# Two subtractions of the attention maxima on GpSimd, the expert normalization on ScalarE, and another form of the normalization ahead of attention

## The chip, the cores and the metric

The kernel runs on one core of one Trainium2 chip. Its engines work side by side, each through its own instructions in order: TensorE (PE; its weight loads are shown apart as PEld), VectorE (DVE), ScalarE (ACT), GpSimd (POOL) and SyncE (SP), whose queue starts the DMA transfers. An instruction may wait for semaphores, and what stands behind it on its engine then waits too. The metric is the device time of one execution in microseconds (us).

## The reference

The input is four images of 64 x 64 positions with 128 channels. Layer 0 is a convolution and state-space block; its result has the shape of the input. Layer 1 works on the 4096 positions of each image as tokens, eight heads of 16:

```python
t = t + attention(ln(t))            # causal, softmax over the keys, then w_proj
t = t + experts(ln(t))              # router over 8 experts, best 2, shares that sum to one
ln(v) = (v - mean(v)) / sqrt(var(v) + 1e-5)     # over the 128 channels
```

## The kernel before

The program is a row of stages with a barrier between them: `conv_front`, `state_scan`, `conv_back`, `attention`, `experts`. The change touches the last three.

**conv_back** takes one image after the other. GpSimd adds the four scan directions of the next image (`add_directions`, three instructions over 4096 columns, lines 1000 and 1003), while VectorE finishes the present one: 32 tiles of 128 tokens are normalized into `xn_tok` (line 1248), turned by TensorE, copied, and multiplied into queries, keys and values.

**attention** handles eight units (four images, two groups of four heads). A unit has 144 steps; a step is one block of 128 keys against 512 queries, and the eight query blocks of a unit take 4, 8, 12 ... 32 steps, so they end at steps 4, 12, 24, 40, 60, 84, 112 and 144. In each step TensorE computes the scores of the next step into a ring of three PSUM buffers, ScalarE takes the exponential from the ring into `weights` (`weigh`, line 1603), and TensorE sums values by these weights. The same ring carries scores that are computed ahead only for their maxima, which VectorE reduces (`maximum`, line 1656). Once all maxima of a later query block are there, they have to become three float16 rows that are appended to its queries:

- VectorE reduces and negates (`negate_maxima`, line 1663), TensorE turns them (`turn_maxima`, line 1558);
- ScalarE writes the first part (`first_part`, line 1616), one step after the turn;
- VectorE subtracts it (`after_first_part`, line 1669), two steps after;
- ScalarE writes the second part (`second_part`, line 1620), three steps after, behind its two exponentials of that step;
- VectorE writes the third part (`third_part`, line 1674), four steps after; SP stores the rows and loads them back (`move_maxima`).

By `TURN_STEPS` this is done at steps 20, 43, 70, 101, 105, 112, 124 and 139 of a unit, called turn 1 to turn 8 below. A prologue does it for the first four query blocks.

When a query block has ended, its sums are inverted and spread: ScalarE copies the block out (line 1610), SP moves the sums, VectorE inverts them (`invert`, line 1680, at steps 7, 15, 23, 33, 43, 63, 87 and 115; the first of them for the last block of the unit before), SP stores and broadcasts them (lines 1423 and 1427), and GpSimd multiplies (line 1649). This one instruction per query block is all that GpSimd has to do in attention before the change.

**experts** takes 32 blocks of 512 tokens, one ahead: while the products of block n are weighed (`weigh`, line 1959) tile by tile on VectorE and summed on GpSimd (lines 1870, 1873, 1876), block n+1 is normalized (`normalise`, line 1905), turned (line 1799) and routed. The order on VectorE is written out:

```python
norm(n + 1, 1 - i)
weigh(n, i, 0)
weigh(n, i, 1)
normalise(n + 1, 1 - i)
weigh(n, i, 2)
weigh(n, i, 3)
choose(n + 1, 1 - i)
shares(n + 1, 1 - i)
```

TensorE has the products of tile 2 in front of the turn of block n+1, and those of tile 3 behind it.

Of the kernel before, what the change touches and what calls it, by code (L numbers as in the profile page):

```python
# [27 lines left out]
P = 128  # L28
# [930 lines left out]
def conv_back(nc, x, w, c, d, scan_out, gate, left, tokens, q_parts, k_parts, k_ones, values):  # L959


    with ExitStack() as ctx:
# [239 lines left out]
        def _(dve):  # L1202
# [4 lines left out]
            for b in range(IMAGES):  # L1207
# [35 lines left out]
                for g in range(CHUNKS + 2):  # L1243
                    if g < CHUNKS:
                        dve.wait_ge(xn_turned, first + max(g - 1, 0))
                        for t in range(BLOCK_TILES):
                            n = g * BLOCK_TILES + t
                            last = nc.vector.tensor_scalar(xn_tok[:, g % 2, t * P:(t + 1) * P], t_tok[:, n, :], moments[:, n, 0:1],
                                                           t_rstd[:, n:n + 1], ALU.subtract, ALU.mult)
                        last.then_inc(xn_done, 1)  # L1250
# [73 lines left out]
def attention(nc, c, c16, d, q_parts, k_parts, k_ones, values, maxima, shares, attended):  # L1324
# [5 lines left out]
    with ExitStack() as ctx:  # L1330
# [8 lines left out]
        m_rest, m_row = sb("m_rest", [TOP, P]), sb("m_row", [TOP, PARTS, P], F16)  # L1339
# [5 lines left out]
                 "m_hi_done m_rest_done m_mid_done m_lo_done m_stored m_loaded o_copied sums_loaded inverted rows_stored inverse_loaded scaled o_stored").split()  # L1345
        (ones_loaded, kv_loaded, q_loaded, scored, weighed, summed, max_scored, maxed, negated, turned,
         m_hi_done, m_rest_done, m_mid_done, m_lo_done, m_stored, m_loaded, o_copied, sums_loaded, inverted, rows_stored, inverse_loaded, scaled, o_stored) = map(sem, names)
# [22 lines left out]
        def target(u, k):  # L1370

            return u * QBLOCKS + (AHEAD + k)
# [97 lines left out]
        def _(pe):  # L1470
# [84 lines left out]
            def turn_maxima(number):  # L1555
                pe.wait_ge(negated, number + 1)
                at_least(pe, m_rest_done, number)
# [34 lines left out]
        def _(act):  # L1592
# [19 lines left out]
            def first_part(number):  # L1612
# [3 lines left out]
                nc.scalar.activation(m_row[:, 0, :], ps_x[0:TOP, 0:P], ACT.Copy, scale=1.0 / ONES).then_inc(m_hi_done, 1)  # L1616

# [23 lines left out]
        @block.gpsimd  # L1641
        def _(pool):

            with pool.Fori(0, UNITS * QBLOCKS // 2) as pair:
                for i in range(2):
                    n = pair * 2 + i
                    pool.wait_ge(inverse_loaded, n * INVERSE_COUNT + INVERSE_COUNT)
                    pool.wait_ge(o_stored, n * 16)
                    nc.gpsimd.tensor_tensor(o_out[:, :], o_sb[:, i, :], inverse[:, :], ALU.mult).then_inc(scaled, 1)  # L1649

        @block.vector
        def _(dve):
# [12 lines left out]

            def after_first_part(number):
                dve.wait_ge(m_hi_done, number + 1)
                at_least(dve, m_lo_done, number)
                nc.vector.scalar_tensor_tensor(out=m_rest[:, :], in0=ps_x[0:TOP, 0:P], scalar=1.0 / ONES, in1=m_row[:, 0, :],
                                               op0=ALU.mult, op1=ALU.subtract).then_inc(m_rest_done, 1)  # L1670

            def third_part(number):
                dve.wait_ge(m_mid_done, number + 1)
                nc.vector.tensor_tensor(m_row[:, 2, :], m_rest[:, :], m_row[:, 1, :], ALU.subtract).then_inc(m_lo_done, 1)
# [15 lines left out]
            for m, j, kk, p, t in PROLOGUE_ITEMS:  # L1690
# [27 lines left out]
def experts(nc, w, c, c16, bias16, attended, tokens, out):  # L1718
# [3 lines left out]
    with ExitStack() as ctx:  # L1722
# [6 lines left out]
        log_var, rstd, eps = sb("log_var", [P, BLOCK_TILES]), sb("rstd", [P, BLOCK_TILES]), sb("eps", [P, 1])  # L1729
        tile_by = lambda name, n, dt=F32: sb(name, [P, BLOCK_TILES, n], dt)  # L1730
# [11 lines left out]
        names = ("ready att_loaded tok_loaded projected added stats_done moments_done log_done rstd_done xn_done xn_turned xn_copied "  # L1742
# [352 lines left out]
```

## Time and profile before

| what | value |
|---|---|
| three runs, median | 8143.56 us (8138.03 to 8144.89) |
| profiled execution, its own time | 8137.17 us |
| its span, first to last instruction | 8135.4 us |
| PE busy | 6962.9 us (86%) |
| DVE busy | 7060.6 us (87%) |
| ACT busy | 5192.2 us (64%) |
| POOL busy | 3763.8 us (46%) |
| mean granted TensorE clock | 0.964 of full speed |

The busy shares are means over stages with different limits, so they have to be read stage by stage. Times of rows are microseconds from the start of the span. The idle time in square brackets is that of the engine just before the instruction, with what ended it.

### The profile page before, as it was taken

The numbers are of one execution on the slowest core, as the hardware profiler recorded it, in microseconds if no ns is written. First come the engines' busy times: TensorE is split into PE (matmuls) and PEld (weight loads), VectorE is DVE, ScalarE is ACT, GpSimd is POOL, SyncE is SP. The second block draws the span as 40 slices with busy tenths as digits, with TensorE's granted clock in tenths as the row PEclk, the third lists the DMA queues.
The fourth block names the chain that finished last, engine by engine and source line by source line (L and its number), as shares of the span: only waits on it lengthen the run. The fifth ranks groups of instructions, "written<-read, shape, count | busy, mean of one in ns | idle before, by whom it ended". The sixth has DMA issues, their size and how long they took to land. (4 is left out here: it accounts for less than half of the span.)

```text
span 8135.4 us, 139253 instructions
## 1 busy us (share of the span) xinstructions
PE 6962.9 (86%) x42272; PEld 2625.0 (32%) x42304; DVE 7060.6 (87%) x7044; ACT 5192.2 (64%) x7895; POOL 3763.8 (46%) x2654
## 2 busy tenths in 40 slices
PE   6768888888888888888856599999999999999777
PEld 2223333333333333333323223232222223222344
DVE  5549999999999999999956698989888898988688
ACT  3346666666666666666645288888888888888300
POOL 0019999999999999999922000000000000000266
PEclk9989999999999999999977699999999999999999
DMA  3336566656656666655666210110101010100122
GB/s 117 107 129 205 198 205 206 202 202 205 205 198 206 206 201 203 206 204 199 207 225 220 82 31 26 31 32 21 36 20 37 14 37 24 34 26 26 48 67 68
DMA packets 541493, 999.76 MB, mean 123 GB/s; under 512 B 87210, under 2 KB 315946, under 8 KB 540106
## 3 DMA queue, kind: packets, MB, share of 16 engines
q1 hardware_dynamic: 541148, 994.86, 36.9%
q8 instruction: 253, 4.15, 0.2%
q14 instruction: 92, 0.75, 0.0%
HBM read 837.33 MB, written 157.25 MB: 122 GB/s over the span
## 5 line engine op out<-in xcount | busy, mean ns | idle before, releaser
L1656 DVE TENSOR_REDUCE at_top<-at_ring 128x2 f32<-128x1024 f32 (+2 forms) x2384 | 2610.6, 1129 | 348.4 <-PE at_ring L1479 216.0
L1603 ACT ACTIVATE at_weights<-at_ring,d 128x1024 f32<-128x1024 f32 (+3 forms) x2304 | 2386.8, 1042 | 509.0 <-PE at_ring L1502 304.1
L923 DVE TENSOR_TENSOR_SCAN ss_h<-ss_ps_decay,ss_carry,ss_drive 128x1024 f32<-128x1024 f32 x1025 | 2408.5, 2350 | 95.0 <-POOL ss_drive L854 57.1
L854 POOL TENSOR_TENSOR ss_drive<-ss_b_sb,ss_dx 128x1024 f32<-128x1024 f32 x1027 | 2420.2, 2357 | 0.1
L769 ACT ACTIVATE ss_ps_decay<-ss_delta,d 128x512 f32 (+1 forms) x2053 | 1399.0, 682 | 1071.8 <-DVE ss_h L923 1071.8
L620 PE MATMUL ss_ps_y<-ss_hc,c 128*128 128x512 f32 x4104 | 1988.8, 599 | 105.8 <-POOL ss_hc L886 105.8
L1649 POOL TENSOR_TENSOR at_o_out<-at_o_sb,at_inverse 128x512 f32<-128x512 f32 x64 | 81.4, 1272 | 3117.8 <-DMA at_inverse<-shares 3117.8
L1550 PE MATMUL at_ps_o<-at_weights,at_v_sb 128*32 128x256 f32 (+2 forms) x16896 | 1368.2, 396 | 14.8 <-ACT at_weights L1603 14.0
L932 DVE TENSOR_TENSOR ss_hc<-ss_h,ss_ps_c 128x832 f32<-128x832 f32 x1025 | 1046.9, 1021 | 41.2
L1489 PE MATMUL at_ring<-at_k_sb,at_q_sb 48*128 48x512 f16 (+3 forms) x4768 | 903.8, 377 | 173.2 <-DVE at_top L1656 47.5
L620 PEld LDWEIGHTS ss_ps_y<-ss_hc,c 128*128 128x128 f32 x4104 | 757.5, 189 | 852.6 <-issue 382.5
L1502 PE MATMUL at_ring<-at_q_sb,at_k_sb 51*128 51x512 f16 (+3 forms) x4612 | 867.0, 373 | 62.1 <-DVE at_top L1656 56.3
L608 PE MATMUL ss_ps_c<-ss_bc,c 96*128 (+1 forms) x2052 | 618.1, 382 | 281.7 <-DVE ss_hc L932 281.1
L886 POOL TENSOR_TENSOR ss_hc<-ss_h,ss_c_sb 128x192 f32<-128x192 f32 x1025 | 608.9, 594 | 250.9 <-PE ss_ps_y L620 179.6
L1502 PEld LDWEIGHTS at_ring<-at_q_sb,at_k_sb 51*128 51x128 f16 x4612 | 221.3, 92 | 1003.2 <-DVE at_top L1656 551.2
L1550 PEld LDWEIGHTS at_ps_o<-at_weights,at_v_sb 128*32 128x32 f32 x16896 | 334.1, 108 | 480.0 <-issue 393.4
L608 PEld LDWEIGHTS ss_ps_c<-ss_bc,c 96*128 96x128 bf16 x2052 | 153.1, 97 | 991.0 <-DVE ss_hc L932 808.8
L1489 PEld LDWEIGHTS at_ring<-at_k_sb,at_q_sb 48*128 48x128 f16 x4768 | 231.8, 94 | 603.5 <-ACT at_weights L1603 418.5
L1815 PE MATMUL ex_ps_e<-w,ex_xn_ch 128*128 128x512 f32 x512 | 266.7, 603 | 54.8 <-DVE ex_product L1959 53.0
L1479 PE MATMUL at_ring<-c 64*128 64x128 bf16 x4232 | 294.3, 219 | 0.0
L1870 POOL TENSOR_TENSOR ex_half<-ex_product 128x512 f32<-128x512 f32 x128 | 162.2, 1267 | 183.1 <-DVE ex_product L1959 183.1
L889 POOL MEMSET ss_carry<- 128x32 f32 x1 | 0.1, 125 | 500.8 <-POOLq L209 500.8
(208 smaller groups left out, 6409.9 us busy)
## 6 DMA issues: line engine op xcount, KB each, us to landing
ss_b_sb<-b_rows SPq DMA_DIRECT2D x1031, 512.0 KB, 3.7
ss_c_sb<-b_rows SPq DMA_DIRECT2D x1028, 96.0 KB, 3.4
ss_x_in<-scan_in SPq DMA_DIRECT2D x66, 512.0 KB, 4.7
scan_in<-cf_dir SPq DMA_DIRECT2D x16, 2048.0 KB, 11.6
scan_out<-ss_y_sb SPq DMA_DIRECT2D x64, 512.0 KB, 4.7
cb_y<-scan_out SPq DMA_DIRECT2D x16, 2048.0 KB, 12.6
ex_att<-attended SPq DMA_DIRECT2D x68, 256.0 KB, 2.8
at_v_sb<-values SPq DMA_DIRECT2D x65, 256.0 KB, 2.9
```

Of the source, the lines that this page charges most:

```text
L608: last = nc.tensor.matmul(ps_c[:, i * BANK:(i + 1) * BANK], select[:, n * P:(n + 1) * P], bc[:, ds(half(q) + i * BANK, BANK)], start=True, ...
L620: nc.tensor.matmul(ps_y[:, bank(i)], ident, hc[:, n % KEPT, bank(i)], start=False, stop=(n == STATES - 1)).then_inc(summed, 1)
L769: nc.scalar.activation(ps_decay[:, at:at + BANK], delta[:, ds(half(q) + i * BANK, BANK)], ACT.Exp, scale=neg_a[:, ds(direction(q) * STATES ...
L854: nc.gpsimd.tensor_tensor(drive[:, n % RING, :], b_sb[:, n % RING, :], dx[:, ds(half(q), STEP)], ALU.mult).then_inc(driven, 1)
L886: nc.gpsimd.tensor_tensor(hc[:, n % KEPT, DVE_SHARE:STEP], h[:, n % KEPT, DVE_SHARE:STEP], c_sb[:, n % RING, :], ALU.mult).then_inc(share_ ...
L923: nc.vector.tensor_tensor_scan(h[:, n % KEPT, :], decay_of(n), drive[:, n % RING, :], initial=carry[:, ds(((q % SCAN_CHUNKS + SCAN_CHUNKS ...
L932: nc.vector.tensor_tensor(hc[:, n % KEPT, 0:DVE_SHARE], h[:, n % KEPT, 0:DVE_SHARE], ps_c[:, 0:DVE_SHARE], ALU.mult).then_inc(multiplied, 1)
L1489: last = nc.tensor.matmul(outs[e], q_sb[rows, j, p, t * P:(t + 1) * P], k_sb[rows, r, p, kk * BANK:kk * BANK + width], start=True, stop=no ...
L1502: last = nc.tensor.matmul(outs[e], k_sb[rows, r, p, y * P:(y + 1) * P], q_sb[rows, i, p, off:BANK], start=True, stop=not diag)
L1550: last = nc.tensor.matmul(ps_o[h * SLOT:(h + 1) * SLOT, first:end], v_sb[:, r, y, h * SLOT:(h + 1) * SLOT], weights[:, x % 2, h // 2, h % ...
L1603: nc.scalar.activation(weights[:, x % 2, p, :, off:BANK], ring[place][:, :].rearrange("p (e q) -> p e q", q=BANK)[:, :, off:BANK], ACT.Exp ...
L1656: nc.vector.reduce_max(top[:, :, p, t, kk], ring[slot][:, :].rearrange("p (e q) -> p e q", q=BANK)[:, :, 0:width], AX.X).then_inc(maxed, 1)
```

## The change

**In conv_back** the tile is normalized by `scalar_tensor_tensor`: the mean is still a scalar per partition, the inverse deviation is a second tensor operand, broadcast over 128 columns.

**In attention** the two subtractions move from VectorE to GpSimd. GpSimd can't read PSUM, so ScalarE writes a copy of all turned maxima, `m_all`, right behind its first part. The second part stays where it was on ScalarE. GpSimd's program is now written out: within a query block it does both subtractions of each turn that falls into the block's steps, and `scale_block` of that query block comes after them.

**In experts** VectorE computes only `offset` (minus mean times inverse deviation, four columns), and ScalarE normalizes the four tiles with a bias and a scale per partition. A load of the activation table is written at the start of the stage.

```diff
-                            last = nc.vector.tensor_scalar(xn_tok[:, g % 2, t * P:(t + 1) * P], t_tok[:, n, :], moments[:, n, 0:1],
-                                                           t_rstd[:, n:n + 1], ALU.subtract, ALU.mult)
+                            last = nc.vector.scalar_tensor_tensor(out=xn_tok[:, g % 2, t * P:(t + 1) * P], in0=t_tok[:, n, :],
+                                                                  scalar=moments[:, n, 0:1], in1=t_rstd[:, n:n + 1].to_broadcast([P, P]),
+                                                                  op0=ALU.subtract, op1=ALU.mult)
...
             def turn_maxima(number):
                 pe.wait_ge(negated, number + 1)
-                at_least(pe, m_rest_done, number)
+                at_least(pe, m_hi_done, number)
+                at_least(pe, m_all_done, number)
...
                 nc.scalar.activation(m_row[:, 0, :], ps_x[0:TOP, 0:P], ACT.Copy, scale=1.0 / ONES).then_inc(m_hi_done, 1)
+                at_least(act, m_rest_done, number)
+                nc.scalar.activation(m_all[:, :], ps_x[0:TOP, 0:P], ACT.Copy, scale=1.0 / ONES).then_inc(m_all_done, 1)
...
         @block.gpsimd
         def _(pool):
-
-            with pool.Fori(0, UNITS * QBLOCKS // 2) as pair:
-                for i in range(2):
-                    n = pair * 2 + i
-                    pool.wait_ge(inverse_loaded, n * INVERSE_COUNT + INVERSE_COUNT)
-                    pool.wait_ge(o_stored, n * 16)
-                    nc.gpsimd.tensor_tensor(o_out[:, :], o_sb[:, i, :], inverse[:, :], ALU.mult).then_inc(scaled, 1)
+            def rest_of_first(number):
+                pool.wait_ge(m_hi_done, number + 1)
+                pool.wait_ge(m_all_done, number + 1)
+                at_least(pool, m_lo_done, number)
+                nc.gpsimd.tensor_tensor(m_rest[:, :], m_all[:, :], m_row[:, 0, :], ALU.subtract).then_inc(m_rest_done, 1)
+
+            def third_part(number):
+                pool.wait_ge(m_mid_done, number + 1)
+                at_least(pool, m_stored, number * 16)
+                nc.gpsimd.tensor_tensor(m_row[:, 2, :], m_rest[:, :], m_row[:, 1, :], ALU.subtract).then_inc(m_lo_done, 1)
+
+            def scale_block(n):
+                pool.wait_ge(inverse_loaded, n * INVERSE_COUNT + INVERSE_COUNT)
+                at_least(pool, o_stored, n * 16)
+                nc.gpsimd.tensor_tensor(o_out[:, :], o_sb[:, n % 2, :], inverse[:, :], ALU.mult).then_inc(scaled, 1)
+
+            for k in range(AHEAD):
+                rest_of_first(k)
+                third_part(k)
+            for u in range(UNITS):
+                for i in range(QBLOCKS):
+                    for x in range(STEPS[i], STEPS[i + 1]):
+                        for k, _ in turned_in(x):
+                            rest_of_first(target(u, k))
+                            third_part(target(u, k))
+                    scale_block(block_of(u, i))
...
                     negate_maxima(m + 1, j, j)
-                    after_first_part(j)
-                    third_part(j)
...
-                        for k, _ in turned_in(x - 2):
-                            after_first_part(target(u, k))
-                        for k, _ in turned_in(x - 4):
-                            third_part(target(u, k))
...
                 nc.scalar.activation(rstd[:, :], log_var[:, :], ACT.Exp, scale=-0.5).then_inc(rstd_done, 1)
+                act.wait_ge(offset_done, n + 1)
+                act.wait_ge(rstd_done, n + 1)
+                act.wait_ge(xn_turned, n)
+                for t in range(BLOCK_TILES):
+                    last = nc.scalar.activation(xn_tok[:, tile_cols(t)], t_sb[:, i, tile_cols(t)], ACT.Identity, bias=offset[:, t:t + 1],
+                                                scale=rstd[:, t:t + 1])
+                last.then_inc(xn_done, 1)
...
             act.wait_ge(ready, 2)
+            nc.scalar.preload_act_table_set("natural_log_exp_and_others")
...
                 dve.wait_ge(moments_done, n * BLOCK_TILES + BLOCK_TILES)
-                dve.wait_ge(xn_turned, n)
-                for t in range(BLOCK_TILES):
-                    last = nc.vector.tensor_scalar(xn_tok[:, tile_cols(t)], t_sb[:, i, tile_cols(t)], moments[:, t, 0:1], rstd[:, t:t + 1],
-                                                   ALU.subtract, ALU.mult)
-                last.then_inc(xn_done, 1)
+                dve.wait_ge(xn_done, n)
+                nc.vector.scalar_tensor_tensor(out=offset[:, :], in0=moments[:, :, 0], scalar=-1.0, in1=rstd[:, :],
+                                               op0=ALU.mult, op1=ALU.mult).then_inc(offset_done, 1)
```

## Rows read from the trace of the kernel before

**Rows 1.** Window of attention behind its prologue: stretch, length, busy by engine, PEclk, DMA.

```profile
4652.00:7612.00 2960.00, 2758.10 (x30272) 878.34 (x30272) 2572.08 (x2560) 2426.39 (x2496) 81.40 (x64) 0.98 0.10 28
```

**Rows 2.** Waits of PE in that stretch: in total, times, longest (us).

```profile
PE at_ring L1502 <- DVE at_top L1656: 56.3, 184, 0.7
PE at_ring L1489 <- ACT at_weights L1603: 43.0, 102, 2.0
```

**Rows 3.** Timeline at turn 1, in the first unit and the last: start, length, engine, line.

```profile
4714.09 0.31 ACT L1620 ACTIVATE at_m_row<-at_m_rest 16x128 f16<-16x128 f32 x1 [0.30 <-DVE at_m_rest L1669]
4716.25 0.23 DVE L1680 RECIPROCAL at_share<-at_sums 128x16 f32<-128x16 f32 x1
4721.38 1.27 POOL L1649 TENSOR_TENSOR at_o_out<-at_o_sb,at_inverse 128x512 f32<-128x512 f32 x1 [18.74 <-DMA at_inverse<-shares]
...
7291.59 0.31 ACT L1620 ACTIVATE at_m_row<-at_m_rest 16x128 f16<-16x128 f32 x1 [0.30 <-DVE at_m_rest L1669]
7298.84 1.27 POOL L1649 TENSOR_TENSOR at_o_out<-at_o_sb,at_inverse 128x512 f32<-128x512 f32 x1 [18.94 <-DMA at_inverse<-shares]
```

**Rows 4.** Timeline at turn 6, in the first unit and the last.

```profile
4951.33 0.29 ACT L1620 ACTIVATE at_m_row<-at_m_rest 16x128 f16<-16x128 f32 x1
4958.27 1.28 POOL L1649 TENSOR_TENSOR at_o_out<-at_o_sb,at_inverse 128x512 f32<-128x512 f32 x1 [71.02 <-DMA at_inverse<-shares]
...
7529.78 0.29 ACT L1620 ACTIVATE at_m_row<-at_m_rest 16x128 f16<-16x128 f32 x1
7536.70 1.27 POOL L1649 TENSOR_TENSOR at_o_out<-at_o_sb,at_inverse 128x512 f32<-128x512 f32 x1 [72.17 <-DMA at_inverse<-shares]
```

**Rows 5.** Timeline at turn 2, in the first unit.

```profile
4772.40 1.27 POOL L1649 TENSOR_TENSOR at_o_out<-at_o_sb,at_inverse 128x512 f32<-128x512 f32 x1 [24.07 <-DMA at_inverse<-shares]
4772.99 0.29 ACT L1620 ACTIVATE at_m_row<-at_m_rest 16x128 f16<-16x128 f32 x1
```

**Rows 6.** Groups by form on POOL in experts: count, busy, mean ns, idle before.

```profile
L1876 POOL TENSOR_TENSOR ex_mixed<-ex_quarter 128x128 f32<-128x128 f32 x121 | 55.4, 458 | 9.5
```

**Rows 7.** Windows around a slow stretch of TensorE's clock within attention.

```profile
5048.00:5053.00 5.00, 3.64 (x38) 1.04 (x36) 5.00 (x5) 3.47 (x6) 1.28 (x1) 0.99 0.23 78
5053.00:5060.00 7.00, 6.74 (x41) 1.27 (x41) 5.08 (x5) 3.59 (x5) 0.00 (x0) 0.52 0.28 78
5060.00:5064.00 4.00, 3.88 (x42) 1.20 (x44) 3.79 (x5) 3.70 (x4) 0.00 (x0) 1.00 0.02 4
```

**Rows 8.** Timeline of DVE in the prologue of attention.

```profile
4559.62 0.28 DVE L1669 SCALAR_TENSOR_TENSOR at_m_rest<-at_ps_x,at_m_row 16x128 f32<-16x128 f32 x1 [0.77 <-ACT at_m_row L1616]
...
4589.75 0.28 DVE L1669 SCALAR_TENSOR_TENSOR at_m_rest<-at_ps_x,at_m_row 16x128 f32<-16x128 f32 x1 [14.06 <-ACT at_m_row L1616]
```

**Rows 9.** Timeline of one block of experts, DVE and POOL.

```profile
7795.63 1.27 POOL L1870 TENSOR_TENSOR ex_half<-ex_product 128x512 f32<-128x512 f32 x1 [4.74 <-DVE ex_product L1959]
7796.60 2.94 DVE L1905 TENSOR_SCALAR ex_xn_tok<-ex_t_sb,ex_moments,ex_rstd 128x128 f32<-128x128 f32 x4
7802.44 1.23 DVE L1959 TENSOR_TENSOR ex_product<-ex_ps_e,ex_mix 128x1024 f32<-128x1024 f32 x1 [1.77 <-PE ex_ps_e L1816]
7803.74 1.28 POOL L1870 TENSOR_TENSOR ex_half<-ex_product 128x512 f32<-128x512 f32 x1 [0.39 <-DVE ex_product L1959]
7805.10 0.74 POOL L1873 TENSOR_TENSOR ex_quarter<-ex_half 128x256 f32<-128x256 f32 x1
7805.29 0.59 DVE L1936 TENSOR_TENSOR ex_is_first<-ex_order,ex_index_f 128x32 f32<-128x32 f32 x1
```

**Rows 10.** ScalarE with a scale and a bias per partition: groups by form, in conv_back.

```profile
L1160 ACT ACTIVATE cb_y<-cb_y,w 128x512 f32<-128x512 f32 x32 | 25.7, 802 | 1.5 <-DVE cb_y L1217 1.0
```

**Rows 11.** The normalization in conv_back by its line, and the timeline beside it.

```profile
L1248 DVE TENSOR_SCALAR cb_xn_tok<-cb_t_tok,cb_moments,cb_t_rstd x128: 333/340/11008, 4182.9 to 4518.4; 128x128 f32<-128x128 f32 x128
...
4182.89 19.13 DVE L1248 TENSOR_SCALAR cb_xn_tok<-cb_t_tok,cb_moments,cb_t_rstd 128x128 f32<-128x128 f32 x2 [1.99 <-issue]
4191.09 10.85 POOL L1003 TENSOR_TENSOR cb_y<-cb_y 128x4096 f32<-128x4096 f32 x1
```

More of the change, by code:

```diff
@@ L1338, in attention @@
         top, neg = sb("top", [P, SIDES, PAIRS, BLOCK_TILES, QBLOCKS]), sb("neg", [P, TOP])
-        m_rest, m_row = sb("m_rest", [TOP, P]), sb("m_row", [TOP, PARTS, P], F16)
+        m_all, m_rest, m_row = sb("m_all", [TOP, P]), sb("m_rest", [TOP, P]), sb("m_row", [TOP, PARTS, P], F16)
         o_sb, inverse, o_out = sb("o_sb", [P, 2, BANK]), sb("inverse", [P, BANK]), sb("o_out", [P, BANK])
@@ L1344, in attention @@
         names = ("ones_loaded kv_loaded q_loaded scored weighed summed max_scored maxed negated turned "
-                 "m_hi_done m_rest_done m_mid_done m_lo_done m_stored m_loaded o_copied sums_loaded inverted rows_stored inverse_loaded scaled o_stored").split()
+                 "m_all_done m_hi_done m_rest_done m_mid_done m_lo_done m_stored m_loaded o_copied sums_loaded inverted rows_stored inverse_loaded scaled o_stored").split()
         (ones_loaded, kv_loaded, q_loaded, scored, weighed, summed, max_scored, maxed, negated, turned,
-         m_hi_done, m_rest_done, m_mid_done, m_lo_done, m_stored, m_loaded, o_copied, sums_loaded, inverted, rows_stored, inverse_loaded, scaled, o_stored) = map(sem, names)
+         m_all_done, m_hi_done, m_rest_done, m_mid_done, m_lo_done, m_stored, m_loaded, o_copied, sums_loaded, inverted, rows_stored, inverse_loaded, scaled, o_stored) = map(sem, names)
         block = ctx.enter_context(nc.Block())
@@ L1664, in negate_maxima @@
                                         negate=True).then_inc(negated, 1)
[L1666 to L1674, printed above, removed]
             def invert(n):
@@ L1729, in experts @@
         log_var, rstd, eps = sb("log_var", [P, BLOCK_TILES]), sb("rstd", [P, BLOCK_TILES]), sb("eps", [P, 1])
+        offset = sb("offset", [P, BLOCK_TILES])
         tile_by = lambda name, n, dt=F32: sb(name, [P, BLOCK_TILES, n], dt)
@@ L1741, in experts @@
         ps_e = [pb(f"ps_e{i}", 2 * BANK) for i in range(2)]
-        names = ("ready att_loaded tok_loaded projected added stats_done moments_done log_done rstd_done xn_done xn_turned xn_copied "
+        names = ("ready att_loaded tok_loaded projected added stats_done moments_done log_done rstd_done offset_done xn_done xn_turned xn_copied "
                  "routed logits_done best_done index_done small second_done gap_done ratio_done mix_done expert_done product_done halved quartered "
                  "tile_mixed out_done").split()
-        (ready, att_loaded, tok_loaded, projected, added, stats_done, moments_done, log_done, rstd_done, xn_done, xn_turned, xn_copied,
+        (ready, att_loaded, tok_loaded, projected, added, stats_done, moments_done, log_done, rstd_done, offset_done, xn_done, xn_turned, xn_copied,
          routed, logits_done, best_done, index_done, small, second_done, gap_done, ratio_done, mix_done, expert_done, product_done, halved, quartered,
@@ L1840, in front @@
                 act.wait_ge(log_done, n + 1)
+                act.wait_ge(offset_done, n)
                 act.wait_ge(xn_done, n)
                 nc.scalar.activation(rstd[:, :], log_var[:, :], ACT.Exp, scale=-0.5).then_inc(rstd_done, 1)
+                act.wait_ge(offset_done, n + 1)
[5 more added lines that the diff above has]
+                last.then_inc(xn_done, 1)
                 act.wait_ge(xn_turned, n + 1)
```

## Prediction

> **What bounds the kernel now.** I read the stages one after the other, since each has its own limit. In the stretch of attention behind its prologue TensorE is busy for 2758 of 2960 us, VectorE for 2572 and ScalarE for 2426, while GpSimd has 81 us of work [rows 1]. So it looks as if GpSimd had room for everything. But the chain of waits shows how closely the other three are coupled: TensorE waits only 43.0 us for ScalarE and 56.3 us for VectorE, in hundreds of waits of under 1 us, the longest 2.0 us [rows 2]. The ring has three buffers, so a delay of ScalarE that is longer than a few steps of the ring is a delay of TensorE, and so of the end. What matters is therefore not how much work GpSimd has, but when it gets to it. In experts VectorE's written order sets the pace, with GpSimd close behind it: between the third tile's sums and the fourth's GpSimd is idle for just 0.39 us [rows 9].
>
> **The maxima: where GpSimd stands when ScalarE needs it.** GpSimd works in order. Its new program does the subtractions of a turn in the query block whose steps hold the turn, behind the `scale_block` of every block before. Turn 1 (step 20) lies in the block of steps 12 to 23, so it stands behind the scaling of the block that ended at step 12, and that waits for an inversion that VectorE does at step 23. ScalarE, however, needs the first subtraction for its second part at the end of step 23. The timeline of before shows both moments: ScalarE writes the second part at 4714.09, VectorE inverts at 4716.25, and after the two trips through DRAM GpSimd scales from 4721.38 to 4722.65 [rows 3]. Only then can the subtraction start; ScalarE would stand still for 4722.65 - 4714.09 = 8.56 us. In the last unit it is 7300.11 - 7291.59 = 8.52 us. The eight units add up to 70.5 us (8.5 to 9.4 each, first and last shown).
>
> Turn 6 (step 112) is the same case: it is the first thing of the last block and stands behind the scaling of the block that has just ended, inverted at step 115, while the second part is due at the end of step 115. 4959.55 - 4951.33 = 8.22 us in the first unit, 8.19 us in the last [rows 4], 68.9 us over the eight. Turn 2 (step 43) stands behind a scaling that ends at 4773.67, 0.68 us after ScalarE's second part at 4772.99 [rows 5]; 7.7 us over the eight. For the other five turns of a unit the scaling ahead of them is done long before ScalarE asks. Sum of the lateness: 147 us.
>
> To this comes the subtraction itself. The trace has none on GpSimd of 16 x 128; the nearest is 128 x 128, 0.46 us [rows 6], with about 0.1 us for the handing over, an estimate. 24 x 0.55 = 13 us. Below it is bounded by VectorE's 0.28 us for the same subtraction [rows 8] (7 us), above by GpSimd's 0.74 us for twice the columns [rows 9] (18 us).
>
> What is queued behind ScalarE's wait: the two exponentials of the next step, the copy of the finished block, everything. TensorE fills what the ring has free and then waits for `weighed`; VectorE runs dry after it. VectorE reaches the inversion all the same, because the maxima ahead of it in that step need only buffers that ScalarE has already freed, so this is a stall and no deadlock. Some of it comes back: VectorE no longer has the subtraction (0.28 us) ahead of the inversion, and after a stall it is no longer behind TensorE, which it otherwise makes wait (56.3 us in all [rows 2]). I take 0.75 us for each of the 16 long stalls, -12 us; bounds 0 and one maximum (about 1.2 us) with the subtraction, -24 us.
>
> **TensorE's clock.** Around 5048 to 5053 TensorE was busy for 3.64 of 5 us, and then had a stretch of 7 us in which the granted clock was 0.52, about the lower of its two levels, 1.2 GHz; there 41 matmuls took 7 us, and 42 took 4 us behind it at 1.00 [rows 7]. A stall of 8 us is emptier than those 5 us, so I expect a slow stretch after each. It costs 7 x (1 - 5.9/10.5) = 3.1 us if it falls wholly behind the stall, nothing if within. I take 2 us for 16 stalls, 32 us; bounds 0 and 50 us.
>
> **What the change gives back in attention.** In the prologue VectorE stood for 14.06 us at its subtraction, because ScalarE's first part waited for the store of the rows before, with the next 24 maxima behind it. That goes: VectorE goes on with the next maxima, for whose buffers TensorE had been waiting. With the subtraction itself 14.3 us, and at the prologue's first and third block 0.77 + 0.28 = 1.05 us each [rows 8]; for the three third parts, which wait in the same way, I take 0.6 us each, an estimate: -18 us; bounds -14 and -20. In the units VectorE loses 128 subtractions of 0.28 us, 36 us, and ScalarE gains 64 copies of 16 x 128, of about 0.3 us as its second part [rows 3], 19 us. Most of both lies beside TensorE's work. I take -10 us; bounds -36 and +19.
>
> **Experts.** The four instructions of `normalise` take 2.94 us, from 7796.60 [rows 9], and the turn waits for them. Now VectorE issues `offset` at 7796.60, with two inputs from SBUF, and GpSimd is in its first sum until 7796.90. The last row of that group shows what this means: `is_first`, 128 x 32 from two SBUF tensors, took 0.59 us and ended at 7805.88, right behind GpSimd's instruction, 7805.84 [rows 9]. So `offset` is done at about 7797.0. Then ScalarE normalizes. It has no such instruction of 128 columns; of 512 columns it takes 0.80 us [rows 10], so four take between 1.2 us (a quarter of the columns, with a fixed part) and 3.2 us; I take 0.4 us each, 1.7 us with the tail. The turn can start at 7798.7 instead of 7799.5, 0.85 us earlier, and with it the products of tile 3, for which VectorE waits 1.77 us [rows 9]. But GpSimd had only 0.39 us of idle time ahead of the fourth tile's sums, and `is_first` has to get past them, as the row shows. So at most about 0.35 us of each block comes out: 32 x 0.35 = -11 us. Bounds: -27 us if GpSimd's order lets VectorE through, +20 us if the four activations take 3.2 us. The table load lies in ScalarE's wait at the start.
>
> **conv_back.** A normalization normally takes 0.340 us, but two of the first took 19.13 us together, in an image in which GpSimd adds scan directions; the second ended at 4202.02, just behind GpSimd's instruction, 4201.94 [rows 11]. That is 18.4 us too much, in three of four images, up to 55 us that TensorE and ScalarE wait for. The new form has two SBUF inputs, as `is_first` has, which waited for GpSimd in the same way [rows 9]. So I take 0. By the Trainium skill, page "GPSIMD Engine Reference", section "8. Key points", GpSimd and VectorE share SBUF interfaces, in contention with VectorE instructions in a two-port mode or with two SBUF inputs; by that rule the time here does not move, and rows 9 agree for the second kind. [...]
>
> **Sum.** 8137.2 + 147 + 13 - 12 + 32 - 18 - 10 - 11 + 0 = 8278 us against the profiled execution. The median of the runs is 6 us above that execution, so I forecast 8284 us, 1.7% slower.
>
> **Rivals.**
> *ScalarE's stall doesn't count* (faster). If the lateness were absorbed, by an order on GpSimd that differs from the one I read or by slack in the ring, what remains is -18 - 10 - 11: 8104 us on the median's scale. It decides where a stall is shorter than what ScalarE can be late, and the longest wait of TensorE for ScalarE, 2.0 us [rows 2], against 8 us speaks against it. 4 in 100.
> *The new form escapes GpSimd in conv_back.* The stalls in attention stay, and about 50 of the 55 us go: 8234 us. For it speaks that `is_first` is another instruction; against it, that it reads the same way. 12 in 100.
> *The offsets are large.* Short stalls, no slow clock and every gain at its bound: 147 + 7 - 24 - 20 - 36 - 27 = +47, which with the freed form gets within 0.2% (16 us, about what a measurement of this kernel can tell from no change). 3 in 100.
>
> **How the numbers follow.** My forecast has 81 in 100. All costs at their upper bounds would be 8137 + 147 + 18 + 50 - 14 + 19 + 20 + 6 = 8383 us; they don't meet. The range from 8205 to 8330 takes in the second rival and most of the clock's bounds and leaves out some 15 in 100. Faster 0.04, same 0.03, slower 0.93.
>
> **What would show it.** Right: ScalarE's second part waits for GpSimd's subtraction some 9 us at turns 1 and 6 and 1 to 2 us at turn 2, 24 waits, 150 us and more; idle time of TensorE behind ScalarE in the same places, with slow clock after it. VectorE's 14 us gap in the prologue is gone. In experts the time from block to block shrinks by a few tenths of a microsecond. The normalization in conv_back still has instructions of 8 to 11 us. Wrong: if GpSimd has subtracted before ScalarE asks, the first term falls; if the 128 instructions of conv_back all take about 0.3 us, the zero there falls.

## The result and the profile after the change

| kernel | median us | runs | ratio to before, 95% interval |
|---|---|---|---|
| before | 8144.23 | 4 (8138.03 to 8147.18) | |
| after | 8301.15 | 4 (8289.81 to 8302.10) | 1.0196 [1.0183, 1.0209] |

The change makes the kernel 2.0% slower, and the interval is clear of 1. The profiled execution took 8302.1 us, with a span of 8300.3 us against 8135.4 us: 164.9 us to be found. I cut both spans at three marks that both traces have: the first negated maxima of the prologue, the last ones, and the last scaling on GpSimd.

| stretch | before, us | after, us | difference |
|---|---|---|---|
| up to the first negated maxima (conv_back and all ahead of it) | 4558.67 | 4556.31 | -2.4 |
| from there to the last negated maxima of the prologue | 90.95 | 76.06 | -14.9 |
| from there to the last scaling (the eight units) | 2960.4 | 3152.7 | +192.4 |
| from there to the end (experts) | 525.4 | 515.2 | -10.2 |

Only the units lose, and they lose more than the whole. The chain of waits after the change, in the stretch of the units (us in total, times, longest), answers to [rows 2]:

```profile
PE at_ring L1490 <- ACT at_weights L1605: 184.8, 120, 8.8
ACT at_m_row L1624 <- POOL at_m_rest L1651: 149.7, 25, 9.1
...
PE at_ring L1503 <- DVE at_top L1679: 51.7, 179, 0.7
```

The first two rows matter. ScalarE's second part waits for GpSimd's subtraction, 149.7 us in all, where before it waited at turn 1 alone, for VectorE's, 0.30 us each time [rows 3]; and TensorE's wait for ScalarE grew from 43.0 us to 184.8 us, its longest from 2.0 us to 8.8 us. What TensorE waits for VectorE stayed as it was, 51.7 us for 56.3. The window over all eight units, answering to [rows 1]:

```profile
4634.00:7787.00 3153.00, 2810.27 (x30278) 879.63 (x30274) 2554.86 (x2432) 2434.18 (x2561) 134.03 (x194) 0.95 0.09 26
```

VectorE and ScalarE have about as much work as before in a stretch that is 193 us longer. TensorE is busy for 52 us more with about the same number of matmuls, and the granted clock has gone from 0.98 to 0.95. GpSimd is still idle for 96% of the stretch. The place is seen at turn 1 of unit 1, first ScalarE, then GpSimd, in the timeline of the changed kernel (start, length, line):

```profile
4694.31 0.25 ACT L1618 ACTIVATE at_m_row<-at_ps_x 16x128 f16<-16x128 f32 x1
4694.47 0.25 ACT L1620 ACTIVATE at_m_all<-at_ps_x 16x128 f32<-16x128 f32 x1
...
4698.03 0.47 ACT L1605 ACTIVATE at_weights<-at_ring,d 128x256 f32<-128x256 f32 x1 [0.97 <-PE at_ring L1480]
4707.63 0.31 ACT L1624 ACTIVATE at_m_row<-at_m_rest 16x128 f16<-16x128 f32 x1 [9.12 <-POOL at_m_rest L1651]
```

```profile
4705.96 1.26 POOL L1661 TENSOR_TENSOR at_o_out<-at_o_sb,at_inverse 128x512 f32<-128x512 f32 x1 [18.78 <-DMA at_inverse<-shares]
4707.18 0.42 POOL L1651 TENSOR_TENSOR at_m_rest<-at_m_all,at_m_row 16x128 f32<-16x128 f32 x1
4708.02 0.42 POOL L1656 TENSOR_TENSOR at_m_row<-at_m_rest,at_m_row 16x128 f16<-16x128 f32 x1 [0.42 <-ACT at_m_row L1624]
```

Both inputs of the subtraction, the first part and the copy of all maxima, were there at 4694.72. GpSimd was idle until 4705.96, but its next instruction was the scaling of another query block, whose factors were still on their way through DRAM. The subtraction came behind it, 12.5 us after its inputs were there, and ScalarE stood for 9.12 us. By ScalarE's timeline the waits of the eight units add up as follows: turn 1 72.2 us (8.93 to 9.12 each), turn 6 67.1 us (8.35 to 8.45 each), turn 2 9.8 us (0.83 to 2.17). That is 149.1 us in 24 waits, and the other five turns have none.

The stall is not the whole price. TensorE's timeline at turn 1 of a later unit:

```profile
5088.84 0.64 PE L1551 MATMUL at_ps_o<-at_weights,at_v_sb 128*32 128x256 f32 x8
...
5091.54 0.39 PE L1503 MATMUL at_ring<-at_q_sb,at_k_sb 51*128 51x512 f16 x2 [0.17 <-DVE at_top L1679]
5100.74 0.61 PE L1490 MATMUL at_ring<-at_k_sb,at_q_sb 48*128 48x512 f16 x2 [8.81 <-ACT at_weights L1605]
5101.14 0.63 PE L1503 MATMUL at_ring<-at_q_sb,at_k_sb 51*128 51x512 f16 x2
...
5102.75 1.08 PE L1551 MATMUL at_ps_o<-at_weights,at_v_sb 128*32 128x256 f32 x8
```

After 8.81 us of waiting the same eight matmuls of line 1551 take 1.08 us where they took 0.64 us, and two of 512 columns 0.61 us where they took 0.39 us. The windows over this place (length, busy time of PE, PEld, DVE, ACT and POOL with instructions, then PEclk) show how long that lasts:

```profile
5090.00:5094.00 4.00, 1.35 (x14) 0.37 (x14) 2.77 (x4) 0.27 (x1) 0.00 (x0) 1.00 0.04 6
5094.00:5101.00 7.00, 0.26 (x2) 0.13 (x4) 0.00 (x0) 1.62 (x3) 2.05 (x3) 0.58 0.27 80
5101.00:5107.00 6.00, 5.56 (x34) 0.97 (x34) 3.86 (x4) 3.87 (x5) 0.00 (x0) 0.50 0.33 85
5107.00:5111.00 4.00, 4.00 (x28) 0.67 (x24) 2.49 (x3) 2.27 (x3) 0.00 (x0) 0.50 0.11 39
5112.00:5116.00 4.00, 3.89 (x38) 0.95 (x34) 3.30 (x4) 3.03 (x3) 0.00 (x0) 0.97 0.00 0
```

The granted clock falls within the stall and stays at 0.50, 1.2 GHz, for some 10 us of work behind it: 28 matmuls in 4 us there, 38 in 4 us once it is back near 2.4 GHz. All 16 long stalls show this in the profile's clock: it falls 2.8 to 5.0 us before ScalarE's second part starts and comes back 6.5 to 13.0 us behind it.

In the prologue the gap of [rows 8] is gone. VectorE's timeline there:

```profile
4572.60 0.19 DVE L1686 TENSOR_REDUCE at_neg<-at_top 128x16 f32<-128x32 f32 x1
4573.88 24.04 DVE L1679 TENSOR_REDUCE at_top<-at_ring 128x2 f32<-128x1024 f32 x24 [1.09 <-PE at_ring L1490]
...
4632.37 0.22 DVE L1686 TENSOR_REDUCE at_neg<-at_top 128x16 f32<-128x64 f32 x1
4636.76 1.23 DVE L1679 TENSOR_REDUCE at_top<-at_ring 128x2 f32<-128x1024 f32 x1 [4.17 <-PE at_ring L1490]
```

VectorE goes from one block's negation to the next block's maxima with a wait of 1.09 us, for TensorE, in place of 14.06 us.

One block of experts, answering to [rows 9], on VectorE, ScalarE and GpSimd:

```profile
7968.09 0.32 DVE L1921 SCALAR_TENSOR_TENSOR ex_offset<-ex_moments,ex_rstd 128x4 f32<-128x4 f32 x1
...
7975.43 0.67 DVE L1945 TENSOR_TENSOR ex_gap<-ex_best 128x4 f32<-128x4 f32 x1
...
7976.22 0.70 DVE L1951 TENSOR_TENSOR ex_is_first<-ex_order,ex_index_f 128x32 f32<-128x32 f32 x1
```

```profile
7968.44 1.65 ACT L1856 ACTIVATE ex_xn_tok<-ex_t_sb,ex_offset,ex_rstd 128x128 f32<-128x128 f32 x4 [1.97 <-DVE ex_offset L1921]
```

```profile
7967.12 1.27 POOL L1887 TENSOR_TENSOR ex_half<-ex_product 128x512 f32<-128x512 f32 x1 [4.73 <-DVE ex_product L1974]
...
7974.80 1.27 POOL L1887 TENSOR_TENSOR ex_half<-ex_product 128x512 f32<-128x512 f32 x1
7976.15 0.72 POOL L1890 TENSOR_TENSOR ex_quarter<-ex_half 128x256 f32<-128x256 f32 x1
```

The four normalizations on ScalarE take 1.65 us. GpSimd has no idle time left between the first tile's sums and the last tile's; the 0.39 us are gone, and the block period fell from 15.48 to 15.18 us (first to last output addition, divided by 31). Three tiny instructions of VectorE end just behind one of GpSimd's: `offset` at 7968.41 behind 7968.39, `gap` at 7976.10 behind 7976.07, `is_first` at 7976.92 behind 7976.87.

The normalization in conv_back by its line (instructions, nanoseconds minimum/median/maximum, first and last start) and the timeline at its longest:

```profile
L1248 DVE SCALAR_TENSOR_TENSOR cb_xn_tok<-cb_t_tok,cb_moments,cb_t_rstd x128: 335/344/11005, 4180.6 to 4516.4; 128x128 f32<-128x128 f32 x128
```

```profile
4180.58 19.72 DVE L1248 SCALAR_TENSOR_TENSOR cb_xn_tok<-cb_t_tok,cb_moments,cb_t_rstd 128x128 f32<-128x128 f32 x3 [1.99 <-issue]
4189.04 10.85 POOL L1003 TENSOR_TENSOR cb_y<-cb_y 128x4096 f32<-128x4096 f32 x1
```

The new form behaves as the old one did [rows 11]: median 344 ns for 340, longest 11.0 us for 11.0.

### The profile page after: what moved, and what is told of

It is laid out like the page before. It is cut to its first block and busy times, and to the rows that moved or that the text cites. A ratio compares the mean times of both kernels' runs of the same rounds, so it can differ in the third digit from the quotient of the medians.

```text
span 8300.3 us, 139358 instructions
## 1 busy us (share of the span) xinstructions
PE 7033.1 (85%) x42304; PEld 2633.5 (32%) x42304; DVE 6968.2 (84%) x6809; ACT 5254.2 (63%) x8096; POOL 3815.2 (46%) x2790
## 5 line engine op out<-in xcount | busy, mean ns | idle before, releaser
L1551 PE MATMUL at_ps_o<-at_weights,at_v_sb 128*32 128x256 f32 (+2 forms) x16896 | 1398.5, 404 | 14.7 <-ACT at_weights L1605 14.0
L1490 PE MATMUL at_ring<-at_k_sb,at_q_sb 48*128 48x512 f16 (+3 forms) x4768 | 921.2, 384 | 302.7 <-ACT at_weights L1605 184.8
L1503 PE MATMUL at_ring<-at_q_sb,at_k_sb 51*128 51x512 f16 (+3 forms) x4612 | 880.6, 379 | 58.4 <-DVE at_top L1679 51.7
L1651 POOL TENSOR_TENSOR at_m_rest<-at_m_all,at_m_row 16x128 f32<-16x128 f32 x68 | 28.4, 417 | 1094.6 <-ACT at_m_all L1620 747.9
L1974 DVE TENSOR_TENSOR ex_product<-ex_ps_e,ex_mix 128x1024 f32<-128x1024 f32 x128 | 153.6, 1220 | 120.8 <-PE ex_ps_e L1824 114.0
```

The costliest lines, as they stand in the source:

```text
L1490: last = nc.tensor.matmul(outs[e], q_sb[rows, j, p, t * P:(t + 1) * P], k_sb[rows, r, p, kk * BANK:kk * BANK + width], start=True, stop=no ...
L1503: last = nc.tensor.matmul(outs[e], k_sb[rows, r, p, y * P:(y + 1) * P], q_sb[rows, i, p, off:BANK], start=True, stop=not diag)
L1551: last = nc.tensor.matmul(ps_o[h * SLOT:(h + 1) * SLOT, first:end], v_sb[:, r, y, h * SLOT:(h + 1) * SLOT], weights[:, x % 2, h // 2, h % ...
```

## The experiments

Four of them (the due order, turn 1 alone, 44 unused matmuls, and the operand in PSUM) ran on one chip, the other four on another, each time beside runs of the kernel before (medians 8137.08 and 8136.24 us there), to which the ratios refer. My theory: the order written for GpSimd makes ScalarE wait, and the half clock behind each stall adds to it; the new form in conv_back waits for GpSimd as the old one did. The main rival: the price lies in the form of the change itself (GpSimd's handing over, or the extra copy), whatever the order.

**GpSimd's instructions in the order in which they fall due.** Each subtraction is placed by its turn, each scaling by its inversion; the instructions are the same.

```diff
+            turns = [(TURN_STEPS[k] + 1, 0, k) for k in range(QBLOCKS)]
+            scales = [(INVERT_STEPS[i] + 3, 1, i) for i in range(QBLOCKS)]
             for u in range(UNITS):
-                for i in range(QBLOCKS):
-                    for x in range(STEPS[i], STEPS[i + 1]):
-                        for k, _ in turned_in(x):
-                            rest_of_first(target(u, k))
-                            third_part(target(u, k))
-                    scale_block(block_of(u, i))
+                for _, scaling, k in sorted(turns + scales):
+                    if not scaling:
+                        rest_of_first(target(u, k))
+                        third_part(target(u, k))
+                    elif u or k:
+                        scale_block(block_of(u, k) - 1)
+            scale_block(UNITS * QBLOCKS - 1)
```

> The changed kernel, but with GpSimd's attention work written in the order in which it falls due (a turn's subtractions one step after its turn, a scaling three steps after its inversion), so that turns 1, 2 and 6 stand ahead of the scaling they stood behind. Theory (the loss is GpSimd's order): the 24 waits of ScalarE for the subtraction go, a unit takes again what it took before, and the prologue's 15 us, conv_back's 2 us and the 10 us of experts stay won: 8144 - 27 = 8117 us, between 8105 and 8122. Rival (the loss is the work itself: subtractions on GpSimd, copies on ScalarE, a longer chain to the store): most of the 192 us that the units lost stays, above 8220 us.

Measured: 8108.14 us (8094.35 to 8112.31), ratio 0.9961 [0.9947, 0.9975], 193 us less than after the change (191 us by the two ratios, times 8144). Turn 1 of unit 1 in its timeline, GpSimd and ScalarE:

```profile
4692.95 0.42 POOL L1651 TENSOR_TENSOR at_m_rest<-at_m_all,at_m_row 16x128 f32<-16x128 f32 x1 [7.76 <-ACT at_m_row L1618]
4696.88 0.42 POOL L1656 TENSOR_TENSOR at_m_row<-at_m_rest,at_m_row 16x128 f16<-16x128 f32 x1 [3.51 <-ACT at_m_row L1624]
4703.89 1.27 POOL L1661 TENSOR_TENSOR at_o_out<-at_o_sb,at_inverse 128x512 f32<-128x512 f32 x1 [6.60 <-DMA at_inverse<-shares]
```

```profile
4696.51 0.29 ACT L1624 ACTIVATE at_m_row<-at_m_rest 16x128 f16<-16x128 f32 x1
```

The subtraction is now ahead of the scaling and done at 4693.37, 3 us before ScalarE asks, and its second part has no idle time ahead of it. TensorE's wait for ScalarE in the units is back to where it was:

```profile
PE at_ring L1490 <- ACT at_weights L1605: 37.3, 96, 0.9
```

The main rival falls: the order alone was the loss. The mean length of a unit is 368.0 us here, 392.4 after the change and 368.2 before, so the 128 subtractions that VectorE no longer makes and the 64 copies that ScalarE makes instead are together worth nothing measurable in the units.

**Only turn 1 ahead of the scaling, turns 2 and 6 behind it as in the change.** Against the run above:

```diff
-            turns = [(TURN_STEPS[k] + 1, 0, k) for k in range(QBLOCKS)]
+            turns = [(TURN_STEPS[k] + (1 if k == 0 else 8), 0, k) for k in range(QBLOCKS)]
```

> The changed kernel with only turn 1's subtractions moved ahead of the scaling; turns 2 and 6 stay behind theirs. Theory (each stall costs its wait and then a stretch of slow TensorE clock): eight waits of 9.0 us and about 4 us each of slow matmuls go, 8301 - 104 = 8197 us. Rival 1 (the slow clock costs nothing): 8301 - 72 = 8229 us. Rival 2 (what one stall costs another part of the unit gives back, or takes over): within 20 us of 8301.

Measured: 8205.32 us, ratio 1.0078 [1.0061, 1.0095], 96 us below after the change: 12 us for each of the eight stalls of turn 1, of which 9.0 us are ScalarE's wait. So some 3 us a stall come behind the wait, and the expectation that counts both (104 us) is nearer than the one that counts the wait alone (72 us).

**The stalls filled with unused matmuls.** To tell whether the clock is what comes behind the wait, TensorE gets 44 matmuls of 128 x 384, into PSUM that nobody reads, in each of the two long stalls of a unit. The stalls stay.

```diff
+FILL = 44
...
                         unit_scores(u, r, x + 1, 1)
+                        if x in (TURN_STEPS[0] + 3, TURN_STEPS[5] + 3):
+                            for _ in range(FILL):
+                                nc.tensor.matmul(ps_x[:, P:BANK], ident16[0], CONSTANTS16.of(c16, "select")[:, 0:BANK - P], start=True, stop=True)
                         unit_max_scores(u, r, late)
```

> The changed kernel with 44 matmuls of 128 x 384 that compute nothing used, put into TensorE's program at the two places of a unit where it waits for ScalarE behind turns 1 and 6; about 7 us of work in waits of 8.4 and 8.8 us. ScalarE's waits stay. Theory (after a stall TensorE works at 1.2 GHz for 5 to 11 us, which makes up about 50 of the 192 us): granted clock 1.00 behind the stalls, 8301 - 50 = 8251 us. Rival (the slow stretch lies within the wait and costs nothing): 8301 us, or more by what the matmuls overrun.

Measured: 8285.46 us, ratio 1.0177 [1.0160, 1.0194], 16 us below after the change, where 50 were expected. TensorE's timeline says why:

```profile
5091.69 0.39 PE L1504 MATMUL at_ring<-at_q_sb,at_k_sb 51*128 51x512 f16 x2 [0.17 <-DVE at_top L1683]
5092.01 7.32 PE L1593 MATMUL at_ps_x<-c 128*128 128x384 bf16 x44
5101.37 0.39 PE L1491 MATMUL at_ring<-at_k_sb,at_q_sb 48*128 48x512 f16 x2 [2.04 <-ACT at_weights L1609]
...
5102.85 0.56 PE L1491 MATMUL at_ring<-at_k_sb,at_q_sb 48*128 48x512 f16 x2 [0.86 <-ACT at_weights L1609]
5103.33 1.08 PE L1552 MATMUL at_ps_o<-at_weights,at_v_sb 128*32 128x256 f32 x8
```

The filling was too short. At this place a wait of 2.04 us stayed, and the clock still fell, later and for less: the eight matmuls take 1.08 us at 5103.33, but the same matmuls at 5106.86 take 0.64 us again. Of the 16 long stalls nine had such a slow stretch behind them, of 3 to 10 us, and seven had none. This run does not settle it.

**The same with 54 and 50 matmuls.**

> The changed kernel with 54 and 50 unused matmuls in the two stalls of a unit instead of none (44 left 2 us of idle time, and slow stretches of 3 to 7 us behind it). Theory (what the stalls cost beyond the wait is TensorE's slow clock): from the second part of turn 1 to the copy at step 40 takes 42 us again instead of 44.5, and 31.4 instead of 33.5 from turn 6 to turn 7; 8297 - 36 = 8261 us, if the matmuls don't overrun. Rival (it is mostly the refilling of the ring, and the clock has little part): within 10 us of the 8285 us with 44.

Measured: 8273.96 us (8260.92 to 8283.92), ratio 1.0170 [1.0153, 1.0187]. That is 27 us below after the change, 21 us by the two ratios, where 36 were expected, and so between the two expectations: the time alone does not decide. The trace, a run of 8268.81 us, separates the two parts. TensorE at turn 1:

```profile
4696.19 8.95 PE L1593 MATMUL at_ps_x<-c 128*128 128x384 bf16 x54
4705.07 0.39 PE L1491 MATMUL at_ring<-at_k_sb,at_q_sb 48*128 48x512 f16 x2
...
4706.86 0.64 PE L1552 MATMUL at_ps_o<-at_weights,at_v_sb 128*32 128x256 f32 x8
```

The window behind the filling, with the granted clock third from the end:

```profile
4705.00:4709.00 4.00, 3.07 (x29) 0.81 (x28) 3.25 (x3) 3.62 (x6) 0.00 (x0) 1.00 0.31 74
```

ScalarE at the same turn:

```profile
4703.70 0.31 ACT L1628 ACTIVATE at_m_row<-at_m_rest 16x128 f16<-16x128 f32 x1 [9.10 <-POOL at_m_rest L1655]
```

ScalarE's wait is what it was, and TensorE's matmuls behind it take 0.64 us at a granted clock of 1.00. None of the 16 long stalls has a slow stretch behind it. To see what that is worth I took, from ScalarE's timeline, the times between fixed instructions of a unit, as means over the eight units:

| kernel | first to second part, turn 1 | second part of turn 1 to the copy-out at step 40 | first to second part, turn 6 | second part of turn 6 to that of turn 7 |
|---|---|---|---|---|
| due order | 4.1 | 42.0 | 5.1 | 31.4 |
| after the change | 13.2 | 44.5 | 13.7 | 33.5 |
| 44 matmuls | 13.5 | 43.7 | 14.1 | 31.8 |
| 54 and 50 matmuls | 13.5 | 41.5 | 14.3 | 31.3 |

The first and third columns hold the stalls, the second and fourth what comes behind them. After the change 2.5 and 2.0 us come behind each stall; with the stalls filled to the end, none, while the stalls remain. So what comes behind the wait is the clock: against the due order (2.5 + 2.0) x 8 = 36 us, against the filled stalls (3.0 + 2.1) x 8 = 41 us. The filled run gives some of it back, since ScalarE's waits grew by 0.3 and 0.6 us a unit, 7 us in all; why they did I have not settled.

**conv_back with the inverse deviation in PSUM.** ScalarE writes it there, so that the normalization has one SBUF input beside the scalar.

```diff
-                nc.scalar.activation(t_rstd[:, :], t_log[:, :], ACT.Exp, scale=-0.5).then_inc(t_rstd_done, 1)
+                nc.scalar.activation(ps_tok[:, 0:TILES], t_log[:, :], ACT.Exp, scale=-0.5).then_inc(t_rstd_done, 1)
...
-                                                                  scalar=moments[:, n, 0:1], in1=t_rstd[:, n:n + 1].to_broadcast([P, P]),
+                                                                  scalar=moments[:, n, 0:1], in1=ps_tok[:, n:n + 1].to_broadcast([P, P]),
```

> The changed kernel with the inverse deviation of conv_back written to PSUM by ScalarE and read from there as the second operand, so that the instruction has one tensor input in SBUF instead of two. Theory (VectorE waits for GpSimd's whole instruction where it reads two SBUF tensors): none of the 128 normalizations takes over 1 us, and 45 to 55 us go: 8250 us. Rival (it waits for another reason, for instance because it writes to SBUF beside GpSimd): two waits of 8 to 11 us per image stay, 8301 us.

Measured: 8240.84 us, ratio 1.0127 [1.0110, 1.0144], 60 us below after the change, 56 us by the two ratios (times 8144). The line and the timeline of VectorE and GpSimd at the place where the changed kernel waits:

```profile
L1248 DVE SCALAR_TENSOR_TENSOR cb_xn_tok<-cb_t_tok,cb_moments,cb_ps_tok x128: 335/340/348, 4180.7 to 4458.1; 128x128 f32<-128x128 f32 x128
```

```profile
4180.73 2.15 DVE L1248 SCALAR_TENSOR_TENSOR cb_xn_tok<-cb_t_tok,cb_moments,cb_ps_tok 128x128 f32<-128x128 f32 x8 [1.96 <-issue]
...
4180.67 8.85 POOL L1000 TENSOR_TENSOR cb_y<-cb_y 128x4096 f32<-128x4096 f32 x1 [4.57 <-DMA cb_y<-scan_out]
4189.60 10.96 POOL L1003 TENSOR_TENSOR cb_y<-cb_y 128x4096 f32<-128x4096 f32 x1
```

None of the 128 takes longer than 348 ns, eight of them pass while GpSimd is in its 8.85 us, and GpSimd's two instructions are only 0.05 and 0.11 us longer than beside the waiting form (8.80 and 10.85 us). The instruction, its operation and its shape are the same as in the change; only the place of one input differs. So in the new form it is the second SBUF input that makes VectorE wait. The old form had one tensor input in SBUF, with two scalars per partition, and waited as long [rows 11]; what it waited for no run here tests.

**Both together**, due order and the operand in PSUM.

> The changed kernel with both: GpSimd's attention work in due order, and the inverse deviation of conv_back read from PSUM. Theory (the two costs lie in different stages and have nothing to do with each other): 29 us below the kernel before by the first and 55 to 57 us more by the second, 8137 - 86 = 8051 us, between 8040 and 8062. Rival (what conv_back gains is waited for again at the start of attention): above 8080 us.

Measured: 8053.43 us (8051.83 to 8055.73), ratio 0.9898 [0.9882, 0.9915]. The two add up, within 5 us: 8301.15 - 193 - 60 = 8048.

**In experts the row of expert numbers in PSUM as well**, on top of the last kernel, so that `is_first` has one SBUF input.

```diff
-        index_f, order = tile_by("index_f", 8), sb("order", [P, EXPERTS])
+        index_f = tile_by("index_f", 8)
...
+        order = ps_router[:, BANK - EXPERTS:BANK]
```

> The combined kernel, with the row of expert numbers kept in PSUM, so that is_first and is_second read one SBUF tensor instead of two. Theory (in experts a block is held back by VectorE's waits for GpSimd's instructions): is_first takes 0.2 us instead of 0.7, and about 0.5 us of each of 32 blocks comes out, 10 to 17 us, 8037 us. Rival (another wait on the way, for gap or for GpSimd's last sum, takes its place): within 5 us of the combined kernel.

Measured: 8045.34 us (8043.86 to 8047.88), ratio 0.9889 [0.9873, 0.9906], 8 us less than the last kernel. `is_first` after the change, and here, by their lines:

```profile
L1951 DVE TENSOR_TENSOR ex_is_first<-ex_order,ex_index_f x33: 193/700/706, 7808.8 to 8295.0; 128x32 f32<-128x32 f32 x33
```

```profile
L1955 DVE TENSOR_TENSOR ex_is_first<-ex_ps_router,ex_index_f x33: 191/192/193, 7554.4 to 8036.8; 128x32 f32<-128x32 f32 x33
...
L1949 DVE TENSOR_TENSOR ex_gap<-ex_best x33: 145/656/672, 7554.0 to 8036.5; 128x4 f32<-128x4 f32 x33
```

Its 0.5 us of waiting are gone in every block, but the block period fell by only 0.09 us, to 15.08, and experts as a whole by 2.6 us (514.3 to 511.7). So in experts the rival is nearer: other waits take most of its place. `gap`, with both inputs in SBUF, still waits, and GpSimd's sums stay full. The larger part of the 8 us lies in the units of attention (2963.1 to 2956.1 us), whose program this edit does not touch, and is no effect of it that these traces show. Of the versions with all of the work in them this is the fastest, and it beats both kernels.

**Shorter sums on GpSimd**, on top of both together: the first two additions of each tile work on half of the columns, and the last addition takes one operand twice, so only part of the products of the experts is summed.

```diff
-                        nc.gpsimd.tensor_tensor(half[:, s, :], product[:, s, 0:w2], product[:, s, w2:2 * w2], ALU.add).then_inc(halved, 1)
+                        nc.gpsimd.tensor_tensor(half[:, s, 0:w4], product[:, s, 0:w4], product[:, s, w2:w2 + w4], ALU.add).then_inc(halved, 1)
...
-                        nc.gpsimd.tensor_tensor(quarter[:, s, :], half[:, s, 0:w4], half[:, s, w4:2 * w4], ALU.add).then_inc(quartered, 1)
+                        nc.gpsimd.tensor_tensor(quarter[:, s, 0:CH], half[:, s, 0:CH], half[:, s, CH:2 * CH], ALU.add).then_inc(quartered, 1)
...
-                        nc.gpsimd.tensor_tensor(mixed[:, i, tile_cols(t)], quarter[:, s, 0:CH], quarter[:, s, CH:2 * CH], ALU.add).then_inc(tile_mixed, 1)
+                        nc.gpsimd.tensor_tensor(mixed[:, i, tile_cols(t)], quarter[:, s, 0:CH], quarter[:, s, 0:CH], ALU.add).then_inc(tile_mixed, 1)
```

> The combined kernel with GpSimd's first two sums of each expert tile over half the columns (256 and 128 instead of 512 and 256; the last takes one operand twice), so that only part of the expert products is summed. Theory (GpSimd, which had 0.39 us of idle time in a block, keeps what the earlier turn wins): with GpSimd out of the way at least another 0.5 us per block comes out, 8051 - 16 = 8035 us or less. Rival (TensorE's order, with the turn between the products of tiles 2 and 3, sets the pace): within 5 us of the combined kernel.

Measured: 8023.76 us, ratio 0.9862 [0.9845, 0.9878], 30 us less than the kernel it builds on. The block period is 14.17 us, and `gap` takes 0.147 us. So in experts, after the change, GpSimd's sums set about 1 us of the block, as its lack of idle time said. Whether by the order of its work or by the waits of VectorE's small instructions, this run does not tell, since it removes both.

## Why the prediction was right, and which terms were off

The forecast was 8284 us in a range from 8205 to 8330; measured were 8301.15 us. The mechanism of the loss is the one predicted; one of the gains did not come. By terms, each span against span:

- **Lateness and handing over, 147 + 13 - 12 = 148 us.** 149.1 us in ScalarE's timeline, in the 24 places named. That the due order brings back the whole loss shows that it was the order. That the sum is so close is in part luck. The scalings ended 139 us in all after ScalarE was ready (147 by the rows of before), so 8 us of relief came where 12 were taken, and the subtractions with their handing over were 0.41 us each, 10 us for 13; the two misses cancel. The reason given for the relief, an earlier inversion, is worth about 3 us of the 8; the rest is a shorter trip through DRAM. By turns, with all three parts, the prediction had 69, 12 and 67 us for turns 1, 2 and 6, and 72.2, 9.8 and 67.1 us were measured.
- **TensorE's clock, 32 us.** 36 to 41 us, by the marks behind the stalls and by the run that filled them. The bounds of 0 to 50 us held it, but I put it 4 to 9 us too low: the slow stretch lies mostly behind the stall, not within it, and lasts 10 to 17 us where the row read was 7 us long.
- **Relief of VectorE and copies of ScalarE, -10 us.** Not there: with the due order a unit takes 368.0 us where it took 368.2. This is the term that missed in kind. VectorE's 36 us less and ScalarE's copies come to nothing together; whether each lies beside TensorE's work or the two cancel, no run here separates. What I took for the part that comes out was not earned from any row.
- **Prologue, -18 us.** -14.9 us. The 14.06 us gap went, but VectorE then waits 1.09 us for TensorE ahead of each of the three later blocks' maxima, which is the 3 us that are missing.
- **Experts, -11 us.** -10.2 us. The four activations took 1.65 us for the 1.7 us assumed, the block 0.30 us less for 0.35, and the reason given, that GpSimd would be the limit, fits the shorter sums, which take away GpSimd's load and VectorE's waits for it together.
- **conv_back, 0.** -2.4 us, with the waits of up to 11.0 us still there. The 2.4 us can't be told from nothing: four further runs with the same program up to that mark put it between 4552.4 and 4557.2 us. By the Trainium skill, page "GPSIMD Engine Reference", section "8. Key points", VectorE instructions with two SBUF inputs contend with GpSimd, as do those in a two-port mode; for two SBUF inputs the run with the operand in PSUM agrees, 11.0 us against 348 ns.

The terms measured are 149 + 36 + 0 - 15 - 10 - 2 = 158 us; the spans differ by 164.9. The rest, about 7 us within the units, I have not attributed to rows; the four runs that share one program of attention, in due order, differ by as much there (2956.1 to 2963.1 us). So the forecast was 17 us low on three accounts: the relief that did not come (10), the clock (4) and the prologue (3), and about 7 us that stay open (with the clock at 41 us it would be 9 and 2), less 7 us of scale: 6 us had been added from the profiled execution to the median, and after the change the median lies 1 us below it.

The rivals. *ScalarE's stall doesn't count*: it does, 149 us of it. *The new form escapes GpSimd*: it doesn't, but the time given for that case, 50 us less, is about what the version in PSUM gains (56 to 60 us). *The offsets are large*: they are not; none but the prologue reached near its bound.

## What to carry to other kernels

An engine with 4% of work can still set the pace, since it works in order: write its program by the steps at which the results are due, and put no instruction that others wait for behind one that waits for a trip through DRAM. Price a stall of engines that are coupled through a ring as the wait and the slow clock behind it, here 9 and 2 to 3 us. Before a VectorE instruction is placed beside long GpSimd work, count its SBUF inputs, and look in the trace at forms with one as well, since the old form here waited too: moving one of the new form's two into PSUM took out waits of up to 11 us, and made the change a gain of 1.0%, together with the order.

## What the runs showed of the hardware

The VectorE instructions with two SBUF inputs that met a running GpSimd instruction here were not slowed in proportion: they ended when it ended. `offset`, `gap` and `is_first` ended 0.02 to 0.05 us behind it in the block shown, and within 0.07 us in the others, and the tiles of conv_back 0.15 us behind it, so that a tile of 0.34 us took 11.0 us. I had not expected an instruction of four columns, `gap`, to be held for 0.5 us in 17 of 33 blocks, nor that a broadcast PSUM operand costs VectorE nothing (340 ns against 344).

TensorE's clock fell to 1.2 GHz within each of the 16 stalls of 8 to 9 us, and after a busy filling even a wait of 2.04 us was followed by a short slow stretch; with 54 or 50 matmuls up to the end of the stall the granted clock stayed at 1.00, 2.4 GHz.
